# A macaron block on one core: attention pairs, head-output buffers, tail loads and the second layer norm rearranged

**Profiler page.** One profiled execution on the slowest core, in us unless ns is written; L12 is line 12 of the kernel. 1 busy time (PEld: TensorE's weight loads), 2 busy tenths in 40 slices (PEclk: granted clock), 3 DMA queues, 4 the chain that ended last, 5 costly groups with the idle time before them and its releaser, 6 DMA issues.

```text
span 894.6 us, 26310 instructions
## 1 busy us (share of the span) xinstructions
PE 609.5 (68%) x10830; PEld 490.8 (55%) x10830; DVE 509.0 (57%) x1713; ACT 294.6 (33%) x473; POOL 221.5 (25%) x219
## 2 busy tenths in 40 slices
PE   3611899850665798997898889998834711799850
PEld 3600466540333687887787778787734700466540
DVE  7977422224741667785777586768558777513210
ACT  2291134350433232433242324232330273044410
POOL 2000548865344000000000000042000000448764
PEclk9999999985785689998999999999985555589985
DMA  5093112336388816372737273843350515113332
GB/s 131 16 274 95 35 28 44 45 28 134 130 207 252 119 40 120 65 125 42 122 61 110 41 129 60 125 104 69 99 115 23 165 55 139 29 28 46 44 30 21
DMA packets 106527, 79.34 MB, mean 89 GB/s; under 512 B 27802, under 2 KB 99635, under 8 KB 106291
## 3 DMA queue, kind: packets, MB, share of 16 engines
q1 hardware_dynamic: 93234, 63.31, 33.0%
q0 software_dynamic: 13184, 14.43, 9.7%
HBM read 50.64 MB, written 27.01 MB: 87 GB/s over the span
## 4 chain that ended last, share of the span: by engine, by line
PE 35%; DVE 23%; POOL 14%; issue 13%; DMA 8%; SPq 3%; ACT 2%; DVEq 0%; POOLq 0%; ACTq 0%
PE banks L1019 7%; POOL out_dram L569 5%; DVE arena L1384 5%; POOL x_mid L569 5%; PE banks L1076 4%; PE banks L1045 4%; PE banks L1022 4%; POOL arena L558 3%; DVE arena L1137 3%; PE banks L1086 2%; DMA key_parts<-arena 2%; PE banks L861 2%; DVE arena L1413 1%; DMA x_mid<-arena 1%; PE banks L1037 1%
## 5 line engine op out<-in xcount | busy, mean ns | idle before, releaser
L792 ACT ACTIVATE arena<-banks 128x1024 f32<-128x1024 f32 x96 | 98.4, 1025 | 193.3 <-PE banks L1045 193.3
L1384 DVE TRANSPOSE_TENSOR_REDUCE arena<-banks 128x32 f32<-128x1024 f32 x96 | 120.0, 1250 | 46.2 <-PE banks L1022 39.2
L1019 PE MATMUL banks<-arena 128*128 128x32 bf16 x3072 | 127.0, 194 | 16.5 <-issue 8.6
L1019 PEld LDWEIGHTS banks<-arena 128*128 128x128 bf16 x3072 | 106.8, 101 | 37.3 <-issue 32.6
L558 POOL DMA_INDIRECT arena<-table,arena x64 | 61.7, 964 | 126.2 <-DVE arena L1294 107.6
L1022 PE MATMUL banks<-arena 96*128 96x64 bf16 x1536 | 82.4, 199 | 7.3 <-issue 7.3
L618 POOL COPY arena<-arena 128x576 f32 (+1 forms) x8 | 5.3, 667 | 293.3 <-PE banks L1076 290.2
L723 ACT ACTIVATE arena<-banks,arena 128x512 f32<-128x512 f32 x64 | 44.0, 688 | 94.4 <-PE banks L948 94.4
L1045 PE MATMUL banks<-arena 128*128 128x64 bf16 x1536 | 65.1, 198 | 3.4 <-issue 3.3
L1022 PEld LDWEIGHTS banks<-arena 96*128 96x128 bf16 x1536 | 62.9, 101 | 8.0 <-issue 8.0
L948 PE MATMUL banks<-arena 128*128 128x512 f32 x128 | 65.2, 646 | 1.8 <-DVE arena L1326 1.8
(11 more groups left out here) (181 smaller groups left out, 1012.2 us busy)
## 6 DMA issues: line engine op xcount, KB each, us to landing
query_parts<-arena SPq DMA_DIRECT2D x8, 768.0 KB, 5.5
arena<-query_parts SPq DMA_DIRECT2D x16, 384.0 KB
table<-arena SPq DMA_DIRECT2D x2, 2176.0 KB, 9.4
arena<-in_L_ffn_fc2s_dram SPq DMA_DIRECT2D x4, 1024.0 KB, 10.8
arena<-query_parts SPq DMA_DIRECT2D x16, 256.0 KB
arena<-query_parts SPq DMA_DIRECT2D x32, 128.0 KB
key_parts<-arena SPq DMA_DIRECT2D x8, 384.0 KB, 6.5
arena<-query_parts SPq DMA_DIRECT2D x16, 192.0 KB
```

The lines of the kernel that those rows point to most:

```text
L792: nc.scalar.activation(dst, psum[:, 2 * r:2 * r + 2, :].rearrange("p u (h n) -> p u h n", h=H), ACT.Exp, scale=HD ** -0.5).then_inc(s_prob, 1)
L1019: pe.matmul(sc[:, :, 2 * a:2 * a + 2], rel_k[:, y:y + P], q_st[:, r, :, q0 + 2 * a:q0 + 2 * a + 2], start=(a == 0), stop=False, skip_group ...
L1384: step(v.tensor_reduce(mp, psum[:, 2 * (s % 3):2 * (s % 3) + 2, :].rearrange("p u (h n) -> p (u h) n", n=32), AX.X, ALU.max, apply_transpo ...
```

**Old kernel.**

| what | number |
|---|---|
| median of three runs | 897.6 us |
| the profiled execution's own time | 896.36 us |
| its span, first to last instruction | 894.6 us |
| busy: TensorE, VectorE, ScalarE, POOL | 609.5, 509.0, 294.6, 221.5 us |
| chain that ended last, by engine | PE 35%, DVE 23%, POOL 14%, issue 13%, DMA 8% |
| expert layer 0, about | 0 to 214 us |
| attention, about | 214 to 690 us; its pairs 287 to 652 us |
| expert layer 1, about | 688 to 895 us |

**Task.**

```python
x = x + 0.5 * ffn(_layernorm(x), gate_w, ln_w, ln_b, fc1s, b1s, fc2s, b2s)
x = x + attn(_layernorm(x), Wq, Wk, Wv, Wo, pek, pev)
x = x + 0.5 * ffn(_layernorm(x), ...)      # the same weights again
```

**Patch.** Six edits to the order and the place of work:

- `in_pairs` writes all eight pairs out on every engine, without a loop.
- o_sb has four buffers with a semaphore each.
- The relative outputs of quarter 2 are loaded from POOL's queue; quarter 3's stay on SP's.
- ScalarE's copies into token order go. VectorE adds with strided operands, and the order of its tail changes.
- The second layer norm takes no statistics. Its mean is zero and its variance is worked out from the first norm's (variance times the square of the inverse deviation).
- In the first norm of both expert layers ScalarE normalises two of every four tiles, with a shift that VectorE makes. The parts of pek are split on POOL, right after its constants.

The diff, cut to its core:

```diff
@@ in_pairs
-        def in_pairs(engine, pair):
-            pair(0, 0, 0)
-            with engine.Fori(0, NP // 2 - 1) as i:
-                pair(2 * i + 1, 1, i)
-                pair(2 * i + 2, 0, i + 1)
-            pair(NP - 1, 1, NP // 2 - 1)
+        def in_pairs(pair):
+            for pr in range(NP):
+                pair(pr, pr % 2, pr // 2)
@@ SP: stores, end of the pairs
-                        sp.dma_start(dst, o_sb[32 * j:32 * j + HD + 1, i % 2]).then_inc(s_ost[i % 2], 16)
+                        sp.dma_start(dst, o_sb[32 * j:32 * j + HD + 1, i % 4]).then_inc(s_ost[i % 4], 16)
...
-                sp.wait_ge(s_score, NS * NP)
-                sp.wait_ge(s_rst, 16 * (NP - 1))
-                load_relative(sp, 2)
                 sp.wait_ge(s_rst, 16 * (NP + 1))
                 load_relative(sp, 3)
@@ POOL: after its constants (moved here from VectorE, there it stood after the last quarter)
+            def parts_of_pek():
+                pool.wait_ge(s_trf, 1)
+                step(pool.tensor_copy(ext_part[:, 0], ext))
+                step(pool.tensor_tensor(ext_rest, ext, ext_part[:, 0], ALU.subtract))
...
+            parts_of_pek()
@@ POOL: last pair
                         pool.wait_ge(s_score, NS * NP)
                         load_outputs(pool, 2)
+                        load_relative(pool, 2)
                         load_inverses(pool, 2)
@@ ScalarE: expert layer
+                def second_half_of_xn(c):
+                    act.wait_ge(s_shift, 4 * n + c + 1)
+                    for t in range(8 * c, 8 * c + 8):
+                        if t % 4 >= 2:
+                            i = nc.scalar.activation(xn[:, t, :], x_sb[:, t, :], ACT.Identity,
+                                                     bias=shift[:, t:t + 1], scale=rstd[:, t:t + 1])
+                            if t % 4 == 3:
+                                i.then_inc(s_xna, 1)
...
-                for k in range(NXB):
-                    act.wait_ge(s_tr, tr + k + 1)
-                    nc.scalar.copy(xnT[:, 512 * k:512 * k + 512], tr_bank(tr + k)).then_inc(s_trf, 1)
-                    if k in (1, 3):
-                        root(QUARTERS[(k + 3) // 2])
+                for c in range(4):
+                    second_half_of_xn(c)
+                    for k in (2 * c, 2 * c + 1):
+                        act.wait_ge(s_tr, tr + k + 1)
+                        nc.scalar.copy(xnT[:, 512 * k:512 * k + 512], tr_bank(tr + k)).then_inc(s_trf, 1)
+                    if c < 2:
+                        root(QUARTERS[c + 2])
+                root(ALL)
                 act.wait_ge(s_centred, n + 1)
                 nc.scalar.activation(logit, logit, ACT.Exp).then_inc(s_exp, 1)
-                root(ALL)
                 act.wait_ge(s_zin, n + 1)
                 for t in range(NT):
-                    last = nc.scalar.activation(zt[:, t, 0:D], xn[:, t, :], ACT.Identity,
-                                                bias=neg_mean[:, t:t + 1], scale=rstd[:, t:t + 1])
+                    last = nc.scalar.activation(zt[:, t, 0:D], xn[:, t, :], ACT.Identity, scale=rstd[:, t:t + 1])
@@ ScalarE: attention
-                    reach(act, s_ost[i % 2], 64 * (2 * pr + {4: -1, 5: 0, 6: 0, 7: 1}[i]))
-                    nc.scalar.copy(o_sb[:, i % 2], psum[:, bank, :].rearrange("p (g n) -> p g n", g=4)
+                    reach(act, s_ost[i % 4], 64 * (pr - 1 if i == AV_LATER1 else pr))
+                    nc.scalar.copy(o_sb[:, i % 4], psum[:, bank, :].rearrange("p (g n) -> p g n", g=4)
                                    ).then_inc(s_chr, 1)
...
-                for c in range(4):
-                    act.wait_ge(s_rel[c], 16 * HD)
-                    nat = o_nat[c].rearrange("p (n j c) -> p j n c", j=4, c=4)
-                    for u in range(4):
-                        last = nc.scalar.copy(nat[:, :, :, u],
-                                              o_rel[c].rearrange("p (j r n) -> p j r n", j=4, r=4)[:, :, 3 - u, :])
-                    last.then_inc(s_turned, 1)
@@ TensorE: expert layer
                     pe.wait_ge(s_xn, n * NXB + k + 1)
+                    pe.wait_ge(s_xna, n * NXB + k + 1)
@@ VectorE: first norm
+                if shared:
+                    a = slice(tiles[0], tiles[-1] + 1)
+                    v.scalar_tensor_tensor(out=shift[:, a], in0=mv[:, a, 0], scalar=-1.0, in1=rstd[:, a],
+                                           op0=ALU.mult, op1=ALU.mult).then_inc(s_shift, 1)
                 for t in tiles:
+                    if shared and t % 4 >= 2:
+                        continue
                     i = v.tensor_scalar(dst[:, t, 0:D], src[:, t, :], mv[:, t, 0:1], rstd[:, t:t + 1],
                                         ALU.subtract, ALU.mult)
@@ VectorE: softmax and second norm
                 dve.wait_ge(s_xn, (n + 1) * NXB)
+                dve.wait_ge(s_xna, (n + 1) * NXB)
                 v.tensor_scalar(res_scale, rstd, 0.5, 1.0, ALU.mult, ALU.add)
...
-                row_statistics(xn, range(NT // 2))
+                step(v.tensor_tensor(vare, rstd, rstd, ALU.mult))
+                step(v.tensor_tensor(vare, vare, mv[:, :, 1], ALU.mult))
+                v.tensor_scalar(vare, vare, EPS, None, ALU.add).then_inc(s_sqrt_in, 1)
...
-                step(row_statistics(xn, range(NT // 2, NT)))
+                inverse_deviations(done=s_zin)
                 dve.wait_ge(s_exp, n + 1)
...
-                variances()
...
-                inverse_deviations()
-                v.scalar_tensor_tensor(out=neg_mean, in0=mv[:, :, 0], scalar=-1.0, in1=rstd, op0=ALU.mult,
-                                       op1=ALU.mult).then_inc(s_zin, 1)
@@ VectorE: tail
                     dve.wait_ge(s_all[c], 32)
-                    dve.wait_ge(s_turned, c + 1)
-                    step(v.tensor_tensor(o_nat[c], o_nat[c], o_all[c], ALU.add))
+                    dve.wait_ge(s_rel[c], 16 * HD)
+                    nat, heads = (a[c].rearrange("p (n j c) -> p j n c", j=4, c=4) for a in (o_nat, o_all))
+                    for u in range(4):
+                        last = v.tensor_tensor(nat[:, :, :, u], heads[:, :, :, u],
+                                               o_rel[c].rearrange("p (j r n) -> p j r n", j=4, r=4)[:, :, 3 - u, :],
+                                               ALU.add)
+                    step(last)
                     v.tensor_tensor(o_nat[c], o_nat[c], o_inv[c], ALU.mult).then_inc(s_nat, 1)
...
                 normalised(0)
+                normalised(1)
                 dve.wait_ge(s_sum, 64)
                 v.reciprocal(sums[:, 3], sums[:, 3]).then_inc(s_inv, 1)
-                normalised(1)
                 residual(0)
                 normalised(2)
                 residual(1)
+                next_statistics(0)
                 residual(2)
-                for c in range(3):
+                normalised(3)
+                for c in range(1, 3):
                     next_statistics(c)
-                normalised(3)
                 next_layer(0)
```

More of the change, by code:

```diff
@@ L101, in macaron_block @@
         mv = place(NT * 2)[0].rearrange("p (t s) -> p t s", s=2)
-        vare, s0, r0, rstd = (place(NT)[0] for _ in range(4))
+        vare, s0, r0, rstd, shift = (place(NT)[0] for _ in range(5))
         x_sb, _ = place(NT * D)
@@ L143, in macaron_block @@
         scan = place(2 * P)[0]
-        neg_mean = place(NT)[0]
         idx_words = place(E * NJ)[0]
@@ L160, in macaron_block @@
         v_pair = v_pair.rearrange("p (r t h n) -> p r t h n", r=2, t=4, h=H)
-        o_sb = place(2 * 512)[0].rearrange("p (r g n) -> p r g n", r=2, g=4)
+        o_sb = place(4 * 512)[0].rearrange("p (r g n) -> p r g n", r=4, g=4)
         r_tmp = place(512)[0]
@@ L256, in macaron_block @@
         s_rr, s_rrd = sem("relative_outputs_reduced"), sem("relative_bank_read")
-        s_ost = [sem(f"head_outputs_stored{i}") for i in range(2)]
+        s_ost = [sem(f"head_outputs_stored{i}") for i in range(4)]
         s_rst = sem("relative_outputs_stored")
@@ L494, in pair @@
                         store_relative(pr)
-                in_pairs(sp, pair)
-                sp.wait_ge(s_score, NS * NP)
-                sp.wait_ge(s_rst, 16 * (NP - 1))
-                load_relative(sp, 2)
+                in_pairs(pair)
                 sp.wait_ge(s_rst, 16 * (NP + 1))
@@ L545, in _ @@
                                base=2 * P - 2, pattern=[[-1, PW]], channel_multiplier=1).then_inc(s_const, 1)
+            def parts_of_pek():
+                pool.wait_ge(s_trf, 1)
+                step(pool.tensor_copy(ext_part[:, 0], ext))
+                step(pool.tensor_tensor(ext_rest, ext, ext_part[:, 0], ALU.subtract))
+                step(pool.tensor_copy(ext_part[:, 1], ext_rest))
+                pool.tensor_tensor(ext_part[:, 2], ext_rest, ext_part[:, 1], ALU.subtract).then_inc(s_ext, 1)
+                n = PW - 1
+                step(pool.tensor_tensor(step_rest[:, 0:n], ext[:, 0:n], ext[:, 1:PW], ALU.subtract))
```

(33 more changed lines are left out.)

33 lines of the change are left out of this document (11 added, 22 removed).

**Effect.** The kernel now needs 3.0% less time.

The changed kernel took 867.02 us in the median of four executions (862.69 to 875.22), the kernel before 894.84 beside it: ratio 0.970, 95% interval 0.963 to 0.977. Two later comparisons, on two chips, gave 0.971 (0.968 to 0.975) and 0.976 (0.967 to 0.985). The forecast was 867.0. The profiled execution of after is the longest of its four, 875.22 us, so a second profile of the same kernel (870.44 us) and a third (869.89 us) stand beside it where executions differ.

What follows compares the result with a forecast made beforehand. A chain of waits bounds the kernel: TensorE leads in the pairs, VectorE between stages, POOL's scatters in the expert stretches. 10.0 - 1.0 + 8.5 + 3.6 + 8.3 = 29.4 off 896.4 gave 867.0 us; range 859 to 873.

Steps and rivals of the forecast that it cites:

- rival of late loads: In the tail, quarter 3's relative loads land late by the whole gain, so the tail gives nothing: 875.3 us; chance 0.14.
- the slower one: In the pairs, TensorE's instruction fetch stalls multiply in one long stream; 38 more make it slower by 1%; chance 0.05.
- the one without stalls: In the pairs, the sixteen straight-code stalls are after-effects of the jumps and go as well: 850.5 us; chance 0.06.
- Second norm: Logits to score copy in both expert stretches: 4.6 us against 9.55, so 5.0 per stretch, 10.0 us saved in all.
- First norm and pek: First head: ScalarE's tiles and POOL's split beside VectorE make the third bank late; -1.0 us, between +0.3 and -3.
- Written-out pairs: Eight pairs: two loop jumps go, 4.2 us each, of which 3.31 is the gap; 8.5 us saved.
- stalls instead of jumps: In the pairs, instruction fetch falls behind as much without the jump, so 8.5 goes: 875.5 us; chance 0.11.
- no gap above 2.5: Sign in the pairs: no TensorE gap over 2.5 us should remain.
- Four buffers: Pairs: ScalarE's 14.1 us of store waits go; TensorE's waits for its copies are worth 3.6 us, between 2 and 5.
- The pairs' sum: Eight pairs: 8.5 us for the jumps and 3.6 for the buffers; 352.9 us predicted against 365.0 before.
- Tail: Tail: 7.6 + 2.7 + 0.9 - 2.6 - 0.3 = 8.3 us saved, between 5 and 11.
- The margin of the fourth quarter: Tail: quarter 3 not before 668.6, its relative outputs there by 667.7 and inverse sums by 668.5; margin under 1 us.

**Why the prediction was right, step by step.**

The time was right to 0.1 us in the first comparison and 1 to 3 us low in the later two. The hit to 0.1 is luck: the forecast took its 29.4 off one execution of 896.4, and the kernel before had a median of 894.84 beside the changed one, so a base 1.6 too high met a gain 1.6 too small. The gain was 27.8, 25.0 and 22.2 us in the three comparisons. The rival of late loads did not happen, nor did the slower one or the one without stalls. The steps:

- **Second norm, 10.0.** Right in mechanism; 5.28 and 5.30 in the profile, 10.6 together, and 9.9 when undone.
- **First norm and pek, -1.0.** Measured -1.3. The trace's one case of a small product at 0.68 led to the right kind of price (0.84, 0.75; each is the rest of a POOL instruction, no fixed 0.5), but the list of what could be hit left the longest out: the normalised tiles themselves went from 1.11 to 2.86. The Trainium skill (SBUF — State Buffer, "Who interferes with whom") also counts a scalar operation in a two-port mode among those that GpSimd shuts out; the 2.86 is in line with it. The third bank came 1.0 late, forecast 1.6, and the 0.5 that the fifth was to take up did not come: it started at 26.02 against 24.82, 1.2 late. Undoing the move shows that the split on POOL costs 1.6 and the halved norm gains 0.3, so for the head the move was a loss.
- **Written-out pairs, 8.5.** The mechanism was right: the gaps of over 3 us at the jumps go, and come back with the loop (2.90 and 3.36). 6.0 alone on the kernel before, 9.6 when undone in the changed kernel. The 0.9 per jump beyond the gap, which the forecast called TensorE slow afterwards, goes with the granted clock. In the kernel before, behind the second jump, it is 0.50 (the lower level) from 509.6 to 512.8 and 1.00 from 513.8 to 516, and sixteen matmuls of one line take 1.06 us and then 0.63:

```profile
510.78 1.06 PE L1045 MATMUL banks<-arena 128*128 128x64 bf16 x16
...
514.61 0.63 PE L1045 MATMUL banks<-arena 128*128 128x64 bf16 x16
```

  What the forecast took as fixed was not: the stalls of straight code. They were 16.5 us before, and in the six profiles of kernels with the changed kernel's pairs they were 16.1, 17.9, 18.3, 19.4, 21.0 and 22.3, 19.2 in the mean. That is 2.7 more, a third of what the rival "stalls instead of jumps" charged; but the three kernels with a loop have 16.5, 13.1 and 23.4 in straight code, so it is not shown that the jumps' time comes back at all. The forecast's mark, no gap above 2.5, failed at 2.76 after, 3.06 in the second profile and 2.56 in another: stalls and no jumps.
- **Four buffers, 3.6.** ScalarE's 14.1 us of waiting went, as forecast, and cost far less than that: 5.1 alone, 4.7 when undone, both with several us of spread. TensorE's waiting was the right row to price it by: its waits for ScalarE in the pairs fell from 7.7 to 3.8 us (mean of the six profiles), 3.9 for the forecast's 3.6.
- **The pairs' sum** should have been 12.1. The same six profiles have 356.1 us in the mean, 8.9 under before's one profile. Of that, 6.7 less for the jumps, 2.7 given back to straight stalls, and 4.9 outside stalls, where the forecast had 3.6 + 1.8 = 5.4: the 3.9 less of waiting for ScalarE and 1.0 less of busy time.
- **Tail, 8.3.** Measured 7.95. No wait ahead of the third or fourth quarter. The strided adds took 2.04 to 2.08 for four, against 1.9 from ScalarE's copies, the row chosen for want of a better one. The dense add they replace took 1.16 to 1.23 in the kernel before, not the 1.25 of another operation, so a quarter cost 0.8 to 0.9 more and not 0.65. The margin of the fourth quarter held: its inverse sums were asked for 11.5 us behind the pairs' end, forecast 11.4 (663.2 less 651.8). The attribution was too simple: the load's move to POOL alone is worth 1.3 of it.
- **What was not in the sum:** the rest of layer 1 is 1.5 us longer. In the profiles of the changed kernel's variants it ran from 173.2 to 176.1, in those of before's from 174.1 to 175.2, so part of it may be spread; it is left open.

Together 10.6 - 1.3 + 8.9 + 7.95 - 1.5 = 24.7, beside the 25.0 of the comparison over five rounds. The forecast's 29.4 was 4 to 5 too much, mostly the pairs' 3.2 and this 1.5; that 867.0 came out all the same is the luck named above.

**What to carry to other kernels.**

Price a removed wait by what the bounding engine waits because of it, not by the wait itself: 14.1 us of ScalarE's waiting were worth 4 to 5. Where TensorE runs a long stream of code, look for idle time ahead of it that nothing releases, and at what the DMA queues issued in the 3 us before: here it was two large loads issued together, and 1.5 us between them gave 8 us. A term that varies from execution to execution, as stalls do, belongs into the range and not into the sum as a constant. And before calling an instruction faster, look at the granted clock of its stretch.

**What the runs showed of the hardware.**

Straight code on TensorE stalls for 0.2 to 3 us at a time while large loads are in flight on the DMA queues: 16 to 22 us in 355, 10 with the loads spread at an equal DMA share, 3 with small ones. Each stall ends 1.2 to 2.2 us behind the end of a 16 KB packet on the instruction queue q8, one for about 255 matmuls and weight loads. Pair loads are not needed for every one: before had 1.62 in the last pair, beside stores and the tail's loads. The instruction queue is one of the core's DMA queues (0.8% of 16 engines over the span), and its packets took 1.25 to 1.31 us in the mean with whole loads and 1.12 with small ones, so it is likely that fetched code stands behind data; the standing itself was not seen. The Trainium skill (DMA: Bandwidth & Descriptors, "Queues, rings and completion order") says that each DMA engine takes turns between queues, a whole packet at a time, which would be such a wait; no run here shows the turns. A jump back cost 2.9 to 3.4 us of gap, and in the kernel before about 0.9 more behind it, with the clock at its lower level (0.50). A small VectorE product beside a POOL product ended with it, 0.02 to 0.03 us behind.
